# Rows of k turned from their 16-bit halves, and the state's product split into three

## The chip, the cores and the metric

The kernel runs on one core of a Trainium2 chip. The metric is the device time of one execution in microseconds.

## The reference, cut to what matters

```python
x = x + linear_attention(layernorm(x))     # B=4, S=2048, D=256, 16 heads of 16
x = x + moe(layernorm(x))                  # 8192 tokens, 8 experts of 512, 2 per token

def step(carry, qkv):                      # q, k are elu(.) + 1
    s, z = carry
    s = s + einsum('bhd,bhm->bhdm', k_i, v_i)
    z = z + k_i
    qs = einsum('bhd,bhdm->bhm', q_i, s)
    qz = einsum('bhd,bhd->bh', q_i, z)[..., None]
    return (s, z), qs / (qz + 1e-06)
```

The attention is causal and linear: a running state s (16 x 16 per head) and a running sum z of k. The kernel keeps z as a 17th column of s, by a column of ones in v.

## The kernel before

The attention part goes over 16 blocks of 128 positions, for the four sequences (b = 0 to 3) together. Each engine runs its own list, `body(0, c)`, once per step c. A step works on four blocks at different stages: block i = c is projected (`fr`), block s = c - 1 is attended (`bk`), block r = c - 2 is normed again and routed (`ro`), and the rows of block q = c - 3 are scattered into the experts' lists in DRAM (`sc`). The order within an engine's list is written by hand; engines meet only at semaphores. After step 18 come a tile table and the experts' tiles, which the diff doesn't touch.

For a block, ScalarE and GpSimd make the features of q and k (m = 0, 1 are q, m = 2, 3 are k): ScalarE reads the projection twice with Relu (`feature_in`), takes an exp (`feature_exp`), and GpSimd adds the two results into `qf` or `kf` in fp32 (`feature`). ScalarE then copies the sum to fp16 (`qk_high`) and GpSimd makes the rest in fp16 (`low`), so that `qkhl[:, t, 0:2]` holds the high halves and `qkhl[:, t, 2:4]` the low ones. SyncE's queue sends `qkhl` of q to DRAM (`send(0)`), loads it back in stacked form as `qst` with six transfers, sends k (`send(1)`), waits, and loads it back as `kst` with three. The next step's `scores(0, 0)` on TensorE waits for these (`stack_in`).

In the step of its attention, each b has four groups of scores (`scores(b, n)`, a mask product and two products of `kst` and `qst`). ScalarE takes each group from PSUM to fp16 (`score_hi`), and DVE the rest (`score_lo`). `attend(b)` on TensorE adds to `pO` the product of q with the state (fp32) and, for each of the 16 heads, three fp16 products with v, whose halves `vhl` come from ScalarE (`v_high`) and GpSimd (`v_low`). It then makes the state's increment in `pU`: the rows of k (128 positions by 128 features) times v, in fp32. DVE masks it (`state_part`), and GpSimd adds it to the state (`state_add`). The rows of k come from `k_rows(n)`, two sequences at a time: `kf` is transposed by TensorE into `pU`, and ScalarE copies it to `kn` (`kn_rows(n)`), early in the step.

`out_transpose(s, b)`, `out_hi` on ScalarE, `out_lo` on DVE and `out_project(s, b)` turn the attended rows and project them. On DVE `norm2_apply` of block r stands between `score_lo(1, 1)` and `out_lo(s, 0)`.

GpSimd's list has the features first, then `rstd` of the next block's norm, then eight scatters, two per b (`scatter(b)`, an indirect DMA each), among the four `state_add`s and `v_low`.

The single-buffered tiles here are `kf`, `qkhl` and `kn`; `v` and `vhl` have two buffers, by the parity of the block.

## Time and profile before

| | |
|---|---|
| median of 3 runs | 1037.3 us (1033.21 to 1037.56) |
| profiled execution | 1037.68 us, of it a span of 1035.9 us |
| mean granted clock of TensorE | 0.978 |
| busy in the span: PE, DVE, ACT, POOL | 958.0, 775.0, 661.3, 625.1 us |
| attention part | from the start to about 590 us |
| experts' tiles | from about 617 us to the end |

The profile comes from one execution. PE is TensorE's matmuls and PEld its weight loads, DVE is VectorE, ACT is ScalarE, POOL is GpSimd, and SPq is SyncE issuing transfers. The duration of a matmul is longer than the distance of its start from the next one's, since they overlap: the price of a matmul in a row of several is the distance. An fp32 product between two tiles that hold numbers stands as two records.

### The profile page before, as it was taken

The numbers are of one execution on the slowest core, as the hardware profiler recorded it, in microseconds if no ns is written. First come the engines' busy times: TensorE is split into PE (matmuls) and PEld (weight loads), VectorE is DVE, ScalarE is ACT, GpSimd is POOL, SyncE is SP. The second block draws the span as 40 slices with busy tenths as digits, with TensorE's granted clock in tenths as the row PEclk, the third lists the DMA queues.
The fourth block names the chain that finished last, engine by engine and source line by source line (L and its number), as shares of the span: only waits on it lengthen the run. The fifth ranks groups of instructions, "written<-read, shape, count | busy, mean of one in ns | idle before, by whom it ended". The sixth has DMA issues, their size and how long they took to land. (4 is left out here: it accounts for less than half of the span.)

```text
span 1035.9 us, 32081 instructions
## 1 busy us (share of the span) xinstructions
PE 958.0 (92%) x10124; PEld 776.6 (75%) x10125; DVE 775.0 (75%) x2208; ACT 661.3 (64%) x1298; POOL 625.1 (60%) x564
## 2 busy tenths in 40 slices
PE   6769999999999999999999869898999999999995
PEld 3547777777777777777777538687999999999994
DVE  5668889888988898889888667456666666666663
ACT  8657877887778777887784435444555555555552
POOL 2125666786778667877685463436655656565665
PEclk9989999999999999999999779999999999999998
DMA  5925996557755765566545563436555665555554
GB/s 158 206 60 115 296 195 169 126 163 190 171 131 160 186 170 136 163 180 174 132 139 131 204 211 62 69 67 90 90 95 88 98 98 88 98 87 97 89 95 51
DMA packets 126352, 137.98 MB, mean 133 GB/s; under 512 B 12400, under 2 KB 119408, under 8 KB 125616
## 3 DMA queue, kind: packets, MB, share of 16 engines
q1 hardware_dynamic: 98112, 99.32, 39.0%
q0 software_dynamic: 25680, 35.01, 18.9%
q10 hardware_dynamic: 2464, 2.38, 0.7%
q8 instruction: 59, 0.97, 0.4%
q14 instruction: 37, 0.30, 0.1%
HBM read 71.08 MB, written 65.60 MB: 132 GB/s over the span
## 5 line engine op out<-in xcount | busy, mean ns | idle before, releaser
L1771 POOL DMA_INDIRECT out<-yt,to_token x135 | 216.3, 1602 | 177.3 <-DMA out<-yt,to_token 77.1
L1187 DVE SCALAR_TENSOR_TENSOR ahl<-pS,ahl 128x512 f16<-128x512 f32 x240 | 161.6, 683 | 46.4 <-ACT ahl L910 43.8
L910 ACT ACTIVATE ahl<-pS 128x512 f16<-128x512 f32 x240 | 141.7, 603 | 63.3 <-PE pS L592 61.7
L1674 POOL DMA_INDIRECT expert_in<-xn,cur x128 | 128.8, 1006 | 38.6 <-issue 34.1
L1110 ACT ACTIVATE g<-pS,b1s 128x256 f32<-128x256 f32 (+1 forms) x140 | 57.3, 462 | 94.4 <-PE pS L507 94.4
L507 PE MATMUL pS<-gT,w1s 128*128 128x256 f16 (+1 forms) x840 | 97.1, 272 | 3.9 <-DVE gT L1584 2.8
L589 PE MATMUL pS<-cbs 128*128 128x512 bf16 x240 | 92.0, 383 | 6.7 <-DMA kst<-qk_parts 6.0
L507 PE MATMUL pF<-w2s,ghl 128*128 x816 | 95.3, 273 | 2.4 <-issue 1.6
L1591 DVE TENSOR_TENSOR ghl<-g,ghl 128x1024 f16<-128x1024 f32 (+1 forms) x68 | 83.0, 1221 | 19.1 <-ACT ghl L1135 19.1
L507 PE MATMUL pU<-w2s,ghl 128*128 x804 | 94.2, 273 | 1.8 <-issue 1.4
L507 PE MATMUL pF<-xT,was 128*128 128x512 f16 x384 | 93.0, 379 | 3.1 <-DVE xT L1192 2.6
L1636 POOL TENSOR_TENSOR rs<-ve,cfs 128x4 f32<-128x4 f32 x31 | 32.2, 1039 | 103.5 <-DVE ve L1157 103.4
L592 PE MATMUL pS<-qst,kst 96*128 96x256 f16 x480 | 92.9, 274 | 0.0
L507 PEld LDWEIGHTS pS<-gT,w1s 128*128 x840 | 80.8, 99 | 15.5 <-issue 5.0
L613 PEld LDWEIGHTS pO<-vhl,ahl 128*128 128x128 f16 x3072 | 85.5, 96 | 6.3 <-DVE ahl L1187 3.6
L613 PE MATMUL pO<-vhl,ahl 128*128 128x17 f16 x3072 | 87.4, 171 | 2.8 <-DVE ahl L1187 2.8
L507 PEld LDWEIGHTS pF<-w2s,ghl 128*128 128x128 f16 x816 | 79.3, 98 | 12.9 <-issue 3.4
L507 PEld LDWEIGHTS pU<-w2s,ghl 128*128 128x128 f16 x804 | 78.2, 98 | 12.5 <-issue 2.8
L1110 ACT ACTIVATE g<-pO,b1s 128x256 f32<-128x256 f32 (+1 forms) x72 | 29.1, 459 | 77.3 <-PE pO L507 77.3
L592 PEld LDWEIGHTS pS<-qst,kst 96*128 96x128 f16 x480 | 47.6, 99 | 34.9 <-issue 1.1
L1135 ACT ACTIVATE ghl<-g 128x1024 f16<-128x1024 f32 (+1 forms) x68 | 72.0, 1060 | 0.1
L1667 POOL TENSOR_TENSOR state<-state,ut 128x272 f32<-128x272 f32 x64 | 51.9, 810 | 30.6 <-DVE ut L1223 29.9
(209 smaller groups left out, 2232.8 us busy)
## 6 DMA issues: line engine op xcount, KB each, us to landing
xg<-expert_in SPq DMA_DIRECT2D x64, 260.0 KB, 3.1
qk_parts<-qkhl SPq DMA_DIRECT2D x32, 512.0 KB, 2.9
qst<-qk_parts SPq DMA_DIRECT2D x96, 128.0 KB
kst<-qk_parts SPq DMA_DIRECT2D x48, 256.0 KB
xs<-x SPq DMA_DIRECT2D x16, 512.0 KB
xr<-x SPq DMA_DIRECT2D x16, 512.0 KB, 4.9
out<-x SPq DMA_DIRECT2D x16, 512.0 KB, 3.3
w1raw<-w SPq DMA_DIRECT2D x16, 256.0 KB
```

The source lines that it names most:

```text
L507: mm = nc.tensor.matmul(out, lhs(a, k), rhs(b_, k), start=(t == 0 and not go_on), stop=(t == len(terms) - 1))
L589: nc.tensor.matmul(o[:], ident16, mask16, start=True, stop=False, skip_group_check=True)
L592: mm = nc.tensor.matmul(o[:, e * 2 * C:(e + 1) * 2 * C], kst[0:STACK, sp_, pr, b * C:(b + 1) * C], qst[0:STACK, sp_, pr, :, b * C:(b + 1) ...
L613: mm = nc.tensor.matmul(pO[:, h * VC:(h + 1) * VC], ahl[:, b % 2, a, h * C:(h + 1) * C], vhl[:, sp_, b_, b, h * VC:(h + 1) * VC], start=False,
L910: nc.scalar.activation(ahl[:, b % 2, 0, n * 4 * C:(n + 1) * 4 * C], score_bank(fr, n)[:], ACT.Relu).then_inc(sc_hi, 1)
L1110: nc.scalar.activation(g[:, p1, f, h * P:h * P + width], hidden[p1][f // 2][:, c0:c0 + width], ACT.Gelu, bias=b1s[:, bass.ds(e * FC + f, 1 ...
L1135: nc.scalar.activation(ghl[:, p1, 0, :, 0:n], g[:, p1, :, 0:n], ACT.Copy).then_inc(g_hi, 1)
L1187: V.scalar_tensor_tensor(ahl[:, b % 2, 1, cols], score_bank(fr, n)[:], 0.0, ahl[:, b % 2, 0, cols], ALU.max, ALU.subtract).then_inc(sc_lo, 1)
L1591: V.tensor_tensor(ghl[:, p1, 1, :, 0:n], g[:, p1, :, 0:n], ghl[:, p1, 0, :, 0:n], ALU.subtract).then_inc(g_lo, 1)
L1667: G.tensor_tensor(sb_, sb_, ut[:, b % 2], ALU.add).then_inc(state_new, 1)
L1674: G.indirect_dma_start(xg_dram, bass.IndirectOffsetOnAxis(ap=cur[:, qp, 2 * b + t:2 * b + t + 1], axis=0), xn2[:, qp, b], None).then_inc(s ...
L1771: G.indirect_dma_start(out, bass.IndirectOffsetOnAxis(ap=to_token[:, c % 2, s:s + 1], axis=0), yt[:, c % 2, s], None, compute_op=ALU.add). ...
```

## The change

The fp32 transposes of `kf` in `k_rows` become fp16 transposes of both halves in `qkhl`, against an fp16 identity, into `pU` seen as 1024 fp16 columns (`k_turned`); `kn` holds the two halves in fp16. The state's increment becomes three fp16 products, high by high, high by low and low by high, of `kn` with `vhl`. The waits follow: `k_rows` waits for the low halves; ScalarE's `qk_high(2)`, which overwrites `qkhl`, waits for `k_rows`, and GpSimd's `feature(2)` no longer does; `v_high` waits until the increments of the block two before are made, and `values` until that block's `v_low` is. In GpSimd's list, `state_add(2)`, `v_low` and `state_add(3)` go ahead of `scatter(2)` and `scatter(3)`.

```diff
--- before.py
+++ after.py
@@ -60,7 +60,7 @@
 PADS = 2 * (E + 1)
 C_TOKEN, C_END = C_PAD + PADS, C_PAD + PADS + STEPS * B
 BR = 32
-H_TRI, H_ONES, H_END = 0, 128, 256
+H_TRI, H_ONES, H_IDENT, H_END = 0, 128, 256, 384
 B_IDENT, B_MASK, B_BLOCK, B_END = 0, P, P + C, P + C + KC * HC * VC
 
 
@@ -80,7 +80,8 @@
     f[:, C_TOKEN:] = p[:, None] + (C * np.arange(STEPS)[:, None] + S * np.arange(B)).reshape(-1)
     h = np.zeros((P, H_END), np.float16)
     h[:, H_TRI:H_TRI + P] = p[:, None] < p
-    h[:, H_ONES:] = 1
+    h[:, H_ONES:H_IDENT] = 1
+    h[:, H_IDENT:] = np.eye(P)
     b = np.zeros((P, B_END), np.float32)
     b[:, B_IDENT:B_IDENT + P] = np.eye(P)
     b[:, B_MASK:B_MASK + C] = np.where(p[:, None] <= p, 0.0, -1e30)
@@ -149,7 +150,7 @@
         xT = sb("xT", [P, 2, KC, B * C], F16, att)
         et = sb("et", [P, 2, B * C], F32, att)
         lt = sb("lt", [P, 2, B * C], F32, att)
-        kn = sb("kn", [P, B, D], F32, att)
+        kn = sb("kn", [P, 2, B, D], F16, att)
         state = sb("state", [P, B, KC, HC * VC], F32, att)
         ut = sb("ut", [P, 2, KC * HC * VC], F32, att)
         rden = sb("rden", [P, 2, H], F32, att)
@@ -213,6 +214,8 @@
         ident = cfs[:, C_IDENT:C_IDENT + P]
         block_mask = cbs[:, B_BLOCK:B_END]
         ident16 = cbs[:, B_IDENT:B_IDENT + P]
+        ident_half = chs[:, H_IDENT:H_IDENT + P]
+        k_turned = pU[:].bitcast(F16).rearrange("p (a n) -> p a n", a=2)
         mask16 = cbs[:, B_MASK:B_MASK + C].unsqueeze(1).to_broadcast([P, 4, C])
 
         route_bank = lambda c, b: [pR, pS[0], pS[1], pF[0]][b] if c == STEPS + 1 else pR
@@ -564,15 +567,17 @@
                 def k_rows(n):
 
                     if n == 0:
-                        pe.wait_ge(qk_f, 4 * s + 4)
+                        pe.wait_ge(qk_lo, 4 * s + 4)
                         if not first_s:
                             pe.wait_ge(ut_done, 4 * s)
                     else:
                         pe.wait_ge(kn_done, 2 * s + 1)
-                    for b in (2 * n, 2 * n + 1):
-                        for k in range(KC):
-                            c0 = (b % 2) * D + k * P
-                            mm = nc.tensor.transpose(pU[:, c0:c0 + P], kf[:, k, b * C:(b + 1) * C], ident)
+                    for a in range(2):
+                        for b in (2 * n, 2 * n + 1):
+                            for k in range(KC):
+                                c0 = (b % 2) * D + k * P
+                                mm = nc.tensor.transpose(k_turned[:, a, c0:c0 + P], qkhl[:, 1, a * KC + k, b * C:(b + 1) * C],
+                                                         ident_half)
                     mm.then_inc(kn_ps, 1)
 
                 def scores(b, n):
@@ -619,8 +624,8 @@
                     if not (first_s and b == 0):
                         pe.wait_ge(ut_done, g)
                     for k in range(KC):
-                        mm = nc.tensor.matmul(pU[:, k * HC * VC:(k + 1) * HC * VC], kn[:, b, k * P:(k + 1) * P],
-                                              v[:, sp_, b, k * HC:(k + 1) * HC].rearrange("p h c -> p (h c)"), start=True, stop=True)
+                        mm = split3(pU[:, k * HC * VC:(k + 1) * HC * VC], lambda a, _: kn[:, a, b, k * P:(k + 1) * P],
+                                    lambda a, _: vhl[:, sp_, a, b, k * HC * VC:(k + 1) * HC * VC], 1)
                     mm.then_inc(u_ps, 1)
 
                 def out_transpose(s, b):
@@ -899,7 +904,8 @@
                     if c >= 2:
 
                         act.wait_ge(u_ps, 4 * s)
-                    nc.scalar.activation(kn[:, 2 * n:2 * n + 2].rearrange("p b d -> p (b d)"), pU[:], ACT.Copy).then_inc(kn_done, 1)
+                    nc.scalar.activation(kn[:, :, 2 * n:2 * n + 2].rearrange("p a b d -> p a (b d)"), k_turned,
+                                         ACT.Copy).then_inc(kn_done, 1)
 
                 def score_hi(b, n):
                     g = 16 * s + 4 * b + n
@@ -937,13 +943,16 @@
                     act.wait_ge(qk_f, 4 * i + m + 1)
                     if c >= 1:
                         act.wait_ge(q_out if m < 2 else k_out, 16 * i)
+                    if c >= 1 and m == 2:
+
+                        act.wait_ge(kn_ps, 2 * i)
                     nc.scalar.activation(qkhl[:, m // 2, m % KC], feature_rows(m, par), ACT.Copy).then_inc(qk_hi, 1)
 
                 def v_high(i=i):
                     par = 0 if c == 1 and front else c % 2
                     act.wait_ge(v_done, 2 * i + 2)
                     if c >= 2:
-                        act.wait_ge(o_ps, 4 * (i - 1))
+                        act.wait_ge(u_ps, 4 * (i - 1))
                     nc.scalar.activation(vhl[:, par, 0].rearrange("p b n -> p (b n)"),
                                          v[:, par].rearrange("p b h c -> p (b h c)"), ACT.Copy).then_inc(v_hi, 1)
 
@@ -1244,7 +1253,7 @@
                 def values(n):
                     dve.wait_ge(v_ps, 2 * i + 1 + n)
                     if c >= 2 and n == 0:
-                        dve.wait_ge(u_ps, 4 * (i - 1))
+                        dve.wait_ge(v_lo, i - 1)
                     V.scalar_tensor_tensor(v[:, par, 2 * n:2 * n + 2, :, 0:HD],
                                            pF[n][:].rearrange("p (b h c) -> p b h c", b=2, h=H), 1.0 / WS,
                                            bvs[:].rearrange("p (h c) -> p h c", h=H).unsqueeze(1).to_broadcast([P, 2, H, HD]),
@@ -1312,9 +1321,6 @@
                 def feature(m):
                     dve.wait_ge(qk_neg, 8 * i + 2 * m + 2)
                     dve.wait_ge(qk_lin, 4 * i + m + 1)
-                    if c == 1 and m == 2:
-
-                        dve.wait_ge(kn_ps, 2)
                     V.tensor_tensor(feature_rows(m, par), et[:, m % 2], lt[:, m % 2], ALU.add).then_inc(qk_f, 1)
 
                 def low(m):
@@ -1650,9 +1656,6 @@
                     if c >= 2 and m == 0:
 
                         pool.wait_ge(o_ps, 4 * (i - 1))
-                    if c >= 1 and m == 2:
-
-                        pool.wait_ge(kn_ps, 2 * i)
                     G.tensor_tensor(feature_rows(m, par), et[:, m % 2], lt[:, m % 2], ALU.add).then_inc(qk_f, 1)
 
                 def low(m):
@@ -1712,16 +1715,15 @@
                     state_add(1)
                 if sc:
                     scatter(1)
+                if bk:
+                    state_add(2)
+                if fr or c == 1:
+                    v_low()
+                if bk:
+                    state_add(3)
                 if sc:
                     scatter(2)
-                if bk:
-                    state_add(2)
-                if sc:
                     scatter(3)
-                if fr or c == 1:
-                    v_low()
-                if bk:
-                    state_add(3)
                 if c == 2:
 
                     pool.wait_ge(pads_set, 4)
```

TensorE, from the middle of a step: the second half of `k_rows`, two groups of scores, the second product of a projection, then `attend(0)`. Before:

```order
L575 MATMUL pU<-cfs,kf 128x128 x4
L589 MATMUL pS<-cbs 128x512
L592 MATMUL pS<-qst,kst 128x256 x2
L507 MATMUL pF<-xT,was 128x512 x6
L607 MATMUL pO<-state,qf 128x136 x2
L613 MATMUL pO<-vhl,ahl 128x17 x48
L622 MATMUL pU<-v,kn 128x136 x2
```

And of the change:

```order
L579 MATMUL pU<-chs,qkhl 128x128 x8
L594 MATMUL pS<-cbs 128x512
L597 MATMUL pS<-qst,kst 128x256 x2
L510 MATMUL pF<-xT,was 128x512 x6
L612 MATMUL pO<-state,qf 128x136 x2
L618 MATMUL pO<-vhl,ahl 128x17 x48
L510 MATMUL pU<-vhl,kn 128x136 x6
```

Nothing moves; four transposes become eight, and two products of the state become six.

GpSimd, from the `rstd` after a step's features to the first feature of the next step. Before:

```order
L1636 TENSOR_TENSOR rs<-ve,cfs 128x4 [waits ln1_ve]
L1674 DMA expert_in<-xn,cur 69632x260 [waits slot_done]
L1674 DMA expert_in<-xn,cur 69632x260
L1667 TENSOR_TENSOR state<-state,ut 128x272 [waits o_ps,ut_done]
L1674 DMA expert_in<-xn,cur 69632x260 x4
L1667 TENSOR_TENSOR state<-state,ut 128x272 [waits o_ps,ut_done]
L1674 DMA expert_in<-xn,cur 69632x260 x2
L1680 TENSOR_TENSOR vhl<-v,vhl 128x1088 [waits v_hi]
L1667 TENSOR_TENSOR state<-state,ut 128x272 [waits o_ps,ut_done]
L1656 TENSOR_TENSOR qf<-et,lt 128x512 [waits o_ps,qk_lin,qk_neg]
```

And of the change:

```order
L1642 TENSOR_TENSOR rs<-ve,cfs 128x4 [waits ln1_ve]
L1677 DMA expert_in<-xn,cur 69632x260 [waits slot_done]
L1677 DMA expert_in<-xn,cur 69632x260
L1670 TENSOR_TENSOR state<-state,ut 128x272 [waits o_ps,ut_done]
L1677 DMA expert_in<-xn,cur 69632x260 x2
L1670 TENSOR_TENSOR state<-state,ut 128x272 [waits o_ps,ut_done]
L1683 TENSOR_TENSOR vhl<-v,vhl 128x1088 [waits v_hi]
L1670 TENSOR_TENSOR state<-state,ut 128x272 [waits o_ps,ut_done]
L1677 DMA expert_in<-xn,cur 69632x260 x4
L1659 TENSOR_TENSOR qf<-et,lt 128x512 [waits o_ps,qk_lin,qk_neg]
```

The last four scatters moved behind two additions to the state and `v_low`, and stand right ahead of the next step's features.

## Rows read from the trace of the kernel before

**Rows 1.** Busy time in a stretch, each engine with its instructions, clock, DMA share, GB/s.

```profile
73.50:556.00 482.50, 463.65 (x5643) 363.23 (x5642) 425.87 (x1297) 375.21 (x748) 347.69 (x316) 1.00 0.65 167
```

**Rows 2.** Waits of PE, 60 to 560 us: total us, times, longest.

```profile
PE pA L641 <- DVE aT L1228: 13.3, 15, 0.9
PE pS L589 <- DMA kst<-qk_parts: 5.7, 7, 1.4
```

**Rows 3.** Timeline of PE, one step: start us, us, what, idle before it.

```profile
315.42 0.39 PE L589 MATMUL pS<-cbs 128*128 128x512 bf16 x1 [0.54 <-DMA kst<-qk_parts]
...
316.52 0.60 PE L575 MATMUL pU<-cfs,kf 128*128 128x128 f32 x4
...
324.23 1.37 PE L613 MATMUL pO<-vhl,ahl 128*128 128x17 f16 x48
325.45 0.71 PE L622 MATMUL pU<-v,kn 128*128 128x136 f32 x4
326.00 0.38 PE L589 MATMUL pS<-cbs 128*128 128x512 bf16 x1
...
330.15 0.28 PE L641 MATMUL pA<-boh,chs 64*128 64x256 f16 x1 [0.94 <-DVE aT L1228]
...
335.47 1.47 PE L507 MATMUL pF<-was,xT 128*128 128x256 f16 x12
```

**Rows 4.** Timeline of ACT in the same step.

```profile
317.30 0.62 ACT L902 ACTIVATE kn<-pU 128x512 f32<-128x512 f32 x1
...
323.61 0.61 ACT L902 ACTIVATE kn<-pU 128x512 f32<-128x512 f32 x1
...
326.64 0.60 ACT L910 ACTIVATE ahl<-pS 128x512 f16<-128x512 f32 x1 [0.26 <-PE pS L592]
327.13 0.72 ACT L930 ACTIVATE et<-et,cfs 128x512 f32<-128x512 f32 x1
```

**Rows 5.** Timeline of POOL, end of the step before and this step.

```profile
312.90 0.96 POOL L1674 DMA_INDIRECT expert_in<-xn,cur  x1 [0.30 <-issue]
...
318.35 2.27 POOL L1680 TENSOR_TENSOR vhl<-v,vhl 128x1088 f16<-128x1088 f32 x1
...
327.92 1.55 POOL L1656 TENSOR_TENSOR kf<-et,lt 128x512 f32<-128x512 f32 x1 [1.40 <-ACT et L930]
329.44 1.34 POOL L1660 TENSOR_TENSOR qkhl<-qf,qkhl 128x512 f16<-128x512 f32 x1
```

**Rows 6.** Timeline of SyncE's queue, transfers as issued.

```profile
138.21 1.29 SPq L427 DMA_DIRECT2D kst<-qk_parts  x3
...
308.40 1.32 SPq L427 DMA_DIRECT2D kst<-qk_parts  x3
...
330.84 0.37 SPq L409 DMA_DIRECT2D qk_parts<-qkhl  x1
...
343.15 1.45 SPq L427 DMA_DIRECT2D kst<-qk_parts  x3
```

**Rows 7.** Timeline of PE, start of another step.

```profile
144.02 0.39 PE L589 MATMUL pS<-cbs 128*128 128x512 bf16 x1 [1.37 <-DMA kst<-qk_parts]
```

**Rows 8.** Groups by form, 60 to 560 us: busy us, mean ns of one, idle before.

```profile
L902 ACT ACTIVATE kn<-pU 128x512 f32<-128x512 f32 x29 | 18.0, 621 | 0.0
...
L956 ACT ACTIVATE xn2T<-pR 128x256 f32<-128x256 f32 x56 | 22.1, 394 | 0.6
```

**Rows 9.** Timeline of DVE in the step of rows 3.

```profile
327.27 0.69 DVE L1187 SCALAR_TENSOR_TENSOR ahl<-pS,ahl 128x512 f16<-128x512 f32 x1 [0.36 <-ACT ahl L910]
327.87 1.89 DVE L1200 SCALAR_TENSOR_TENSOR xn<-x,mv,rs 128x256 f32<-128x256 f32 x2
329.68 0.41 DVE L1228 TENSOR_TENSOR aT<-pA,aT 128x256 f16<-128x256 f32 x1
```

**Rows 10.** Timeline of POOL, end of step 16 and start of step 17.

```profile
588.59 0.75 POOL L1667 TENSOR_TENSOR state<-state,ut 128x272 f32<-128x272 f32 x1 [2.17 <-DVE ut L1223]
...
595.51 1.04 POOL L1636 TENSOR_TENSOR rs<-ve,cfs 128x4 f32<-128x4 f32 x1
```

More of the change, by code:

```diff
@@ L1714, in body @@
                     scatter(1)
-                if sc:
-                    scatter(2)
                 if bk:
                     state_add(2)
-                if sc:
-                    scatter(3)
                 if fr or c == 1:
@@ L1724, in body @@
                     state_add(3)
+                if sc:
+                    scatter(2)
+                    scatter(3)
                 if c == 2:
```

## The prediction

> **What bounds the kernel now.** I read the stretches first, then the grouped waits of TensorE, then one block engine by engine. The attention part, 73.5 to 556 us, holds 14 full steps of `body`; TensorE is busy for 463.65 of 482.50 us at a granted clock of 1.00 [rows 1], so one step takes 482.5 / 14 = 34.46 us and the matmul engine looks like the bound. But it waits for two things only: in every step for `aT` ahead of `out_project(s, 0)`, 0.9 us (15 waits, 13.3 us), and in seven steps for the stacked k rows ahead of `scores(0, 0)` (5.7 us) [rows 2]. Both are ends of chains that start at the same event, so I follow them from there.
>
> Call S the start of `scores(0, 0)`: S = 315.42 in the step shown, after a wait for the `kst` transfer [rows 3]. Two chains leave S.
>
> The PE chain: S to the `out_project(s, 0)` that waits 0.94 us for DVE at 330.15 [rows 3] is 14.73 us. A step without a wait for `kst` takes the mean less those waits, 34.46 - 5.7 / 14 = 34.05 us, so 19.3 us of matmuls follow, up to the next step's `scores(0, 0)`. In all 34.05 us.
>
> The transfer chain: S, then ScalarE's queue (which has no idle time from `kn_rows(0)` at 317.30 to the 0.26 us ahead of `score_hi(1, 1)` at 326.64 [rows 4]), `feature_exp(2)` at 327.13, GpSimd's `feature(2)` at 327.92, which had been waiting 1.40 us for it, `low(1)`, which ends at 329.44 + 1.34 = 330.78 [rows 5], and `send` of q at 330.84; k is sent behind q's loads, and the `kst` loads are issued at 343.15 [rows 6]. From S that is 27.73 us. The loads issued at 308.40 let PE start at 315.42 [rows 3, 6]: 7.02 us more. Sum 34.75 us, so this chain, not PE's work, sets the steps in which PE waits at L589. Its last link varies: 5.81 us in the step of 144.02 [rows 6, 7]; the mean of the chain is near the mean step, 34.5 us.
>
> **The change part by part.**
>
> *The state's product on PE.* One L622 pair of products is 4 fp32 records; it starts at 325.45 and the next work at 326.00, 0.55 us [rows 3]. It becomes 6 fp16 products of 136 columns. Twelve fp16 products of 256 columns took 1.47 us with the last one's 0.27, so one starts every 0.109 us, 0.43 ns a column [rows 3, 8]; 136 columns are 0.058 us, six are 0.35. Saved: 0.20 us per `attend`, 0.80 per step, 12.8 us in 64. The nearest row for a floor is L613, 48 products of 17 columns in 1.37 us, 0.025 each [rows 3]: a weight load of 16-bit data fits beneath 0.058.
>
> *The transposes.* Before, 4 fp32 transposes per `k_rows` take 0.60 us with the last one's 0.27, so they start 0.11 apart [rows 3]. After, 8 of 16 bits. No row has such a transpose; the column rate gives 128 x 0.43 = 0.055 us, so 8 cost 0.44, the same. The bounds: nothing saved or lost at 0.055, and 0.11 each (the price of the fp32 ones) would add 0.44 per `k_rows`, 0.9 per step. I take 0: the 16-bit matmul rows run at one column per 0.43 ns without exception.
>
> *`kn_rows` on ScalarE.* The copy goes from 512 to 1024 elements a partition. PSUM copies of 256 and 512 elements take 394 and 621 ns [rows 8], 0.89 ns an element, so 512 more are 0.45 us, twice per step. From below the extra cost is nothing (if 16-bit elements went two at a time), from above it is the whole second copy, 0.62. I take 0.45, as the two rows differ by element count alone and the ACT rows with 16-bit outputs are no faster (L910, 0.60 for 512 [rows 4]). The Trainium skill, "ScalarE: Activation LUTs", Step-by-step, says that throughput is 1 element per cycle whatever the function, fp32 and bf16 alike, 0.833 ns each; by that figure the two copies would add 0.85 us per step instead of 0.91, and the rest of the sum stays.
>
> Where this goes: both copies sit in the stretch of ScalarE's queue that has no idle time, ahead of everything on both chains. `score_hi(1, 1)` had 0.26 us of slack [rows 4], so it and `feature_exp(2)` are 0.91 - 0.26 = 0.65 us late. GpSimd waited for that exp, so `feature(2)`, `low(1)`, both sends and the `kst` loads are 0.65 late too: the transfer chain becomes 0.65 longer. DVE's `score_lo(1, 1)` at 327.27 follows `score_hi(1, 1)` (0.36 idle before it), `norm2_apply` and `out_lo(s, 0)` at 329.68 are queued behind it without idle time [rows 9], so PE's wait of 0.94 us grows: the engine resumes 0.65 later, while the 0.2 us it saved in `attend(0)` only lengthens the wait. PE then wins 0.2 in each of three `attend`s; DVE's queue is dense near `scores(3, 2)` and `(3, 3)`, so I count half of these 0.6 us. PE chain: 34.05 + 0.65 - 0.3 = 34.4.
>
> *GpSimd's order.* `state_add(2)`, `v_low`, `state_add(3)` go ahead of the last four scatters. The same instructions, so GpSimd reaches `feature(0)` at the same time, and the 1.40 us ahead of `feature(2)` [rows 5] covers small slips. `v_low` starts near 313.4 (312.6, 0.3 ahead of the scatter at 312.90, and 0.8 of `state_add`) in place of 318.35 [rows 5]; its reader is `attend(0)`, whose products with v start at 324.23 [rows 3], so nothing was late there. If ScalarE's `v_high` were later than that, the four scatters queued behind `v_low` wait with it, then `feature(0)`; the same cover serves. For the `kst` transfer the scatters of pairs 2 and 3 (issued from 312.90 [rows 5]) leave its window of 308.40 to 315.42. A scatter's packets leave a few us after its issue, so it is mostly those of pairs 0 and 1 that share that window, and they stay: I take no relief. From above, relief is 7.02 - 5.81 = 1.2 us [rows 3, 6, 7].
>
> *The waits.* `k_rows` now waits for `low(3)` in place of `feature(3)`; that must precede even the `kst` loads, issued 7 us ahead of it. `qk_high(2)` on ScalarE waits for `k_rows(1)`, which PE has done before 324.23, while `feature(2)` ends at 327.92 + 1.55 [rows 3, 5]. `values` and `v_high` wait for work of the step before. All nothing. Were one late, ScalarE's whole queue would wait.
>
> *The end of the attention part.* In step 16 `state_add(3)` runs at 588.59 when DVE releases it [rows 10]; by the code all four of the last scatters went before it, in time in which GpSimd would have waited. Now they follow it, 4 x 1.26 = 5.1 us (1.26 is 0.96 and the 0.30 between two [rows 5]), then the two of `scatter(0)`, 2.5 more, then the `rstd` that now starts at 595.51 [rows 10]: 589.4 + 7.6 = 597.0, 1.4 us late. That `rstd` heads the router's last pass and the tile table. Step 16 has idle time on ScalarE and keeps perhaps 0.5 us of PE's saving. The first steps have the longer copies on a dense ScalarE queue too, at most 0.9 us; I take 0.4, as a long wait for the first-layer weights lies behind them.
>
> **Sum.** Seven steps that wait for `kst`: 7 x 0.65 = 4.55. Seven that don't, and have some slack: between the PE chain's 0.35 and 0.65, I take 0.45, 3.15. End 1.4, start 0.4, step 16 -0.5. Together 9.0 us on the profiled execution's 1037.68 (span 1035.9 and 1.8 around it): 1046.7. That execution lies 0.4 above the median of the runs, 1037.3, so against it 1046.3; I say 1046.
>
> **The rivals.**
> 1. *PE's saving counts, the change is faster.* For it: PE is 96% busy in [rows 1]. It needs the transfer chain to shrink by more than the copies add: relief above 0.65 us per step, from the moved scatters. With the full 1.2 us the chain is 34.5 + 0.65 - 1.2 = 33.95 and PE's chain 34.4 becomes the bound; only if ScalarE's delay also vanished (16-bit reads at double speed) would a step be 34.05 - 0.8 = 33.25, 1.2 less than now, and the time 1037 - 17 = 1020. With half of that, 1029. Against it: two things must come together. The point from which it decides is the `kn` copy below 0.75 us together with `kst` landing within 6 us. 0.12.
> 2. *The two cancel.* Relief of about 0.5 us in `kst`'s landing, or a cheaper copy alone: steps stay between 34.3 and 34.6, end and start add 1 to 2: 1036 to 1042. For it: the landing time does vary by 1.2 us. 0.27.
> 3. *Slower by more.* 16-bit transposes at 0.11 each put 0.9 us on PE, half of it ahead of the wait, and `kst`, now later, meets the loads of the next `x`: up to 0.4 per step more, 6 us: 1052. 0.10.
> The forecast itself holds 0.51.
>
> **The numbers.** 0.5% (5.2 us) is about what a measurement of this kernel can tell from no change. Slower by over 0.5%: the forecast and rival 3, 0.61; same 0.27; faster 0.12. The range leaves out the faster case and the outer part of rival 3: 1036 to 1051. The forecast's own range is 1042 to 1050.
>
> **What would show it.** `kn<-pU` at about 1.07 us; six products of the state within 0.35 us; `send` of q 16.1 us after S in place of 15.42; PE's wait at `out_project(s, 0)` at 1.7 to 1.8 us in place of 0.94; the wait for `kst` present in most steps; `kst` landing as long after its issue as now. The forecast is wrong if that `kst` link shrinks to below 6.4 us, or if `score_hi(1, 1)` isn't later against S.

## The result, and the profile after

The change takes 1046.96 us (median of 10 runs, 1041.88 to 1051.71) beside 1037.43 us for the kernel before (10 runs on the same chip, 1032.91 to 1039.84): a ratio of 1.0103, 95% interval 1.008 to 1.0126. The forecast was 1046. The total is near, and it was put together from wrong pieces whose errors cancel, as the rows below show: that it came out is luck in part.

The profiled execution of the change took 1041.51 us (span 1039.7, clock 0.977), the fastest of its twelve recorded executions, which go up to 1051.71 and have mean clocks of 0.970 to 0.978. So its span shows where time goes, and the medians say how much: 5 us of the change's median stand in no trace. First the stretches (columns as in [rows 1]; the third from the end is the granted clock):

```profile
73.50:556.00 482.50, 457.31 (x5855) 349.92 (x5851) 421.03 (x1293) 383.56 (x745) 343.43 (x310) 1.00 0.64 166
575.00:600.00 25.00, 15.11 (x182) 10.05 (x180) 13.06 (x55) 8.66 (x15) 8.25 (x9) 0.85 0.71 270
600.00:640.00 40.00, 30.04 (x175) 20.81 (x176) 25.95 (x95) 14.89 (x27) 19.11 (x17) 0.71 0.34 109
```

The last two stretches of the kernel before:

```profile
575.00:600.00 25.00, 20.91 (x198) 14.36 (x196) 15.95 (x59) 9.97 (x18) 12.34 (x13) 0.76 0.68 263
600.00:640.00 40.00, 31.31 (x210) 21.77 (x211) 26.28 (x101) 16.56 (x29) 18.52 (x17) 0.83 0.39 119
```

In the steps TensorE is busy for 6.3 us less than in [rows 1], as meant, ScalarE for 8.4 us more. What the table cannot say is at which end of the attention part the time is lost. Three rows of TensorE's timeline bound the parts: `scores(0, 0)` of steps 2 and 15, and the first product of the first experts' tile. Of the change:

```profile
72.14 0.38 PE L594 MATMUL pS<-cbs 128*128 128x512 bf16 x1
...
522.79 0.39 PE L594 MATMUL pS<-cbs 128*128 128x512 bf16 x1
...
627.73 0.39 PE L510 MATMUL pS<-gT,w1s 128*128 128x256 f16 x1 [0.30 <-DVE gT L1590]
```

And of the kernel before:

```profile
73.52 0.38 PE L589 MATMUL pS<-cbs 128*128 128x512 bf16 x1
...
521.78 0.38 PE L589 MATMUL pS<-cbs 128*128 128x512 bf16 x1
...
620.71 0.39 PE L507 MATMUL pS<-gT,w1s 128*128 128x256 f16 x1 [1.03 <-DVE gT L1584]
```

| stretch | before | change | difference |
|---|---|---|---|
| start to step 2 | 73.52 | 72.14 | -1.4 |
| 13 steps, 2 to 15 | 448.26 (34.48 each) | 450.65 (34.67 each) | +2.4 |
| step 15 to the first tile, the handover | 98.93 | 104.94 | +6.0 |
| first tile to the end of the span | 415.2 | 412.0 | -3.2 |

The handover costs most. The last line is no gain of the change: in the thirteen kernels profiled here this stretch takes 412.0 to 415.7 us whatever the order or the copy, and nothing here explains it. Without those 3.2 us the profiled execution would stand at 1044.7.

Of the +2.4 us of the steps, about 1.2, by an estimate, is one event of this execution: in step 8 TensorE waited 1.86 us for `kst` up to 280.50, and its granted clock was at the lower level from 281.9 to 285.2 us, so that the send of q left 17.06 us after that step's S, in the other steps about 15.84. The kernel before has no such stretch in its steps, and its longest wait there is 1.37 us. In the second profile of the change the clock did not fall, behind a wait of 1.76 us, and the steps are as long (34.68).

**The handover.** GpSimd's timeline of the change at the end of step 16 and the start of 17; it answers to [rows 10]:

```profile
586.07 0.76 POOL L1670 TENSOR_TENSOR state<-state,ut 128x272 f32<-128x272 f32 x1 [4.39 <-DVE ut L1232]
586.98 0.99 POOL L1677 DMA_INDIRECT expert_in<-xn,cur  x1
...
592.07 0.96 POOL L1677 DMA_INDIRECT expert_in<-xn,cur  x1 [0.30 <-issue]
600.19 0.96 POOL L1677 DMA_INDIRECT expert_in<-xn,cur  x1 [7.16 <-issue]
601.17 1.04 POOL L1642 TENSOR_TENSOR rs<-ve,cfs 128x4 f32<-128x4 f32 x1
```

The same stretch of the kernel before:

```profile
585.45 0.97 POOL L1674 DMA_INDIRECT expert_in<-xn,cur  x1 [0.30 <-issue]
...
591.33 0.98 POOL L1674 DMA_INDIRECT expert_in<-xn,cur  x1 [1.99 <-DVE cur L1303]
594.52 0.96 POOL L1674 DMA_INDIRECT expert_in<-xn,cur  x1 [2.21 <-issue]
```

The four late scatters are issued from 586.98, the first of `scatter(0)` is at 592.07, and then GpSimd stands for 7.16 us ahead of the second; before it stood there too, for 2.21. The `rstd` is behind it. Its input `ve` was there long before, by DVE's timeline of the change:

```profile
590.97 0.16 DVE L1166 TENSOR_REDUCE ve<-mv 128x4 f32<-128x8 f32 x1
```

So `rstd` starts 10.0 us after its input (601.17 - 591.13). Before, `ve` was made at 594.32 to 594.48 and `rstd` started at 595.51, 1.0 us later:

```profile
594.32 0.16 DVE L1157 TENSOR_REDUCE ve<-mv 128x4 f32<-128x8 f32 x1
```

What keeps GpSimd? The transfers by queue (packets, MB, share of 16 engines; q1 is SyncE's queue with the `w2raw` and `b2s` loads, q0 GpSimd's), in the change from 587 to 591 (GpSimd's has no row there), and from 591 to 598.2:

```profile
q1 hardware_dynamic: 240, 1.70, 101.8%
...
q1 hardware_dynamic: 609, 2.02, 76.3%
q0 software_dynamic: 239, 0.67, 23.2%
```

The first four scatters are issued from 586.98 to 590.79 and move nothing up to 591, while the loads fill the engines. 239 of the 240 recorded packets of the five pass between 591 and 598.2, and GpSimd goes on at 600.19. From the issue at 586.98 to the first packet at 591.13 it is 4.15 us; for the scatter of 574.96, with no load beside it, it is 1.55. The kernel before has the same delay, 4.5 us from the scatter of 584.16 to its first packet at 588.62, but its GpSimd waits for DVE meanwhile. The chain that ended last names the rest of the way in this execution: GpSimd's fourteen remaining scatters in a row, the landing of one of the last, the load of the first tile's rows.

```profile
593.03 7.16 issue
...
618.65 0.96 POOL expert_in L1677
619.91 1.02 DMA expert_in<-xn,cur
621.48 3.45 DMA xg<-expert_in
625.07 1.10 PE pR L821 x4
```

This is not the only way to the first tile. In the kernel before, and in experiments 1, 4, 5 and 7, the chain is followed back only to ScalarE's first activation for the experts (617.85 before). By the code it waits for the lists and for ScalarE's transfers of padding rows, which stand behind the router; the last of them is issued at 620.97 us in the change and at 614.09 in the kernel before. So this way is as late as the other. TensorE is busy for 15.11 of the 25 us from 575 to 600 in place of 20.91, and the granted clock from 600 to 640 us is 0.71 in place of 0.83, a mix of its two levels, 1.2 and 2.4 GHz.

**A step.** Waits of TensorE in the change, 60 to 560 us, answering to [rows 2]:

```profile
PE pA L646 <- DVE aT L1237: 18.2, 15, 1.3
PE pS L594 <- DMA kst<-qk_parts: 7.1, 9, 1.9
```

TensorE's timeline of the same step as [rows 3], which starts at S = 316.10 here:

```profile
316.10 0.39 PE L594 MATMUL pS<-cbs 128*128 128x512 bf16 x1 [0.29 <-DMA kst<-qk_parts]
...
317.20 0.61 PE L579 MATMUL pU<-chs,qkhl 128*128 128x128 f16 x8
317.65 0.18 PE L672 MATMUL pR<-cnt,chs 128*128 128x32 f16 x1
...
326.17 0.52 PE L510 MATMUL pU<-vhl,kn 128*128 128x136 f16 x6
326.53 0.38 PE L594 MATMUL pS<-cbs 128*128 128x512 bf16 x1
...
331.25 0.28 PE L646 MATMUL pA<-boh,chs 64*128 64x256 f16 x1 [1.31 <-DVE aT L1237]
```

Eight transposes take 0.45 us and six products 0.36, both as forecast. ScalarE's timeline of that step, answering to [rows 4], with a few rows more:

```profile
317.98 1.04 ACT L907 ACTIVATE kn<-pU 128x1024 f16<-128x1024 f16 x1
318.89 0.86 ACT L981 ACTIVATE one_exp<-mx 128x1 f32<-128x1 f32 x4
...
327.08 0.77 ACT L931 ACTIVATE lt<-pF,linb 128x512 f32<-128x512 f32 x1
327.65 0.69 ACT L916 ACTIVATE ahl<-pS 128x512 f16<-128x512 f32 x1
```

And two rows of the kernel before that [rows 4] left out:

```profile
317.78 0.86 ACT L972 ACTIVATE one_exp<-mx 128x1 f32<-128x1 f32 x4
...
325.65 0.72 ACT L925 ACTIVATE lt<-pF,linb 128x512 f32<-128x512 f32 x1
```

A copy occupies the queue for the distance to the next start: 0.91 us (318.89 - 317.98) in place of 0.48 (317.78 - 317.30). The forecast had +0.45 each, right. But `score_hi(1, 1)` is only 0.33 us later against S: 327.65 - 316.10 = 11.55, before 326.64 - 315.42 = 11.22. The slack ahead of it was larger than the 0.26 that the row gave. `lt` at 325.65 was followed at 326.64, a distance of 0.99, where the same instruction without a wait has 0.57 (327.65 - 327.08): 0.42 us of slack. Recorded durations on ScalarE overlap the next instruction (0.77 recorded at 327.08, 0.57 of distance), so the idle time in brackets is short by the overlap. SyncE's queue in the change, the same step, answering to [rows 6]:

```profile
331.94 0.37 SPq L412 DMA_DIRECT2D qk_parts<-qkhl  x1
```

The send of q leaves 15.84 us after S, before 15.42. That is +0.42, where 0.65 was forecast.

### The profile page after: what moved, and what is told of

Read it like the earlier page. It is cut to its first block, busy times and chain, and to the rows that moved or that the text cites. A ratio compares the mean times of both kernels' runs of the same rounds, so it can differ in the third digit from the quotient of the medians.

```text
span 1039.7 us, 32593 instructions
## 1 busy us (share of the span) xinstructions
PE 948.9 (91%) x10380; PEld 762.2 (73%) x10381; DVE 772.3 (74%) x2208; ACT 673.2 (65%) x1298; POOL 626.6 (60%) x564
## 4 chain that ended last, share of the span: by engine, by line
PE 40%; DMA 20%; ACT 17%; issue 9%; POOL 5%; DVE 5%; SPq 4%; POOLq 0%; DVEq 0%; ACTq 0%
DMA qk_parts<-qkhl 9%; PE pF L510 8%; PE pU L510 7%; PE pS L510 7%; DMA out<-yt,to_token 5%; PE pA L510 5%; DMA kst<-qk_parts 5%; ACT ahl L916 4%; PE pO L510 3%; ACT kn L907 3%; SPq L435 3%; ACT et L930 3%; ACT et L936 2%; PE pO L618 2%; POOL expert_in L1677 2%
## 5 line engine op out<-in xcount | busy, mean ns | idle before, releaser
L916 ACT ACTIVATE ahl<-pS 128x512 f16<-128x512 f32 x240 | 146.9, 631 | 53.3 <-PE pS L597 51.1
L510 PE MATMUL pF<-w2s,ghl 128*128 x816 | 95.2, 273 | 2.3 <-issue 1.5
L1642 POOL TENSOR_TENSOR rs<-ve,cfs 128x4 f32<-128x4 f32 x31 | 32.2, 1039 | 96.7 <-DVE ve L1166 96.4
L510 PEld LDWEIGHTS pF<-w2s,ghl 128*128 128x128 f16 x816 | 79.5, 98 | 12.7 <-issue 3.3
```

What stands on the lines that cost most here:

```text
L510: mm = nc.tensor.matmul(out, lhs(a, k), rhs(b_, k), start=(t == 0 and not go_on), stop=(t == len(terms) - 1))
L916: nc.scalar.activation(ahl[:, b % 2, 0, n * 4 * C:(n + 1) * 4 * C], score_bank(fr, n)[:], ACT.Relu).then_inc(sc_hi, 1)
```

## The experiments

All are timed in rounds against the kernel before, on one of four chips each; its median there lies between 1034.25 and 1036.43 us, and the ratio is not that of the medians. The steps and the handover are read in each trace as in the three rows above; S to the send of q is the median of the steps 2 to 15.

| run | median us | ratio, 95% interval | step us | S to send | handover us | wait ahead of the 2nd `scatter(0)` of step 17 |
|---|---|---|---|---|---|---|
| before | | | 34.48 | 15.42 | 98.9 | 2.21 |
| the change again | 1047.7 | 1.0125 (1.0094 to 1.0156) | 34.68 | 15.83 | 105.1 | 7.20 |
| 1 order only | 1043.65 | 1.0066 (1.0039 to 1.0093) | 34.56 | 15.42 | 104.8 | 6.72 |
| 2 old order | 1039.08 | 1.0025 (1.0002 to 1.0049) | 34.59 | 15.83 | 101.6 | 2.21 |
| 3 last step old | 1036.34 | 1.0019 (0.9996 to 1.0043) | 34.60 | 15.84 | 96.8 | 2.21 |
| 4 high copy only | 1037.46 | 1.0015 (0.9989 to 1.0041) | 34.32 | 15.29 | 107.0 | 7.20 |
| 5 late turn | 1047.17 | 1.0098 (1.0065 to 1.0131) | 34.45 | 15.27 | 111.9 | 7.25 |
| 6 late turn, last step old | 1036.90 | 1.0008 (0.9984 to 1.0031) | 34.40 | 15.32 | 102.3 | 2.21 |
| 7 rstd first | 1041.93 | 1.0058 (1.0032 to 1.0084) | 34.64 | 15.84 | 103.4 | 5.40 |
| 8 late loads | 1043.46 | 1.0067 (1.0031 to 1.0104) | 34.96 | 15.84 | 103.1 | 2.27 |
| 9 last step old, rstd first | 1035.69 | 1.0008 (0.9975 to 1.0041) | 34.64 | 15.85 | 95.2 | 1.58 |
| 10 before, rstd first | 1036.99 | 0.9998 (0.9968 to 1.0029) | 34.45 | 15.42 | 99.1 | 1.58 |
| 11 late turn, last step old, rstd first | 1035.04 | 0.9997 (0.9972 to 1.0022) | 34.28 | 15.34 | 96.0 | 1.58 |

One profile per kernel stands behind the last four columns. A profiled execution lies up to 6 us from its kernel's median, so the ratios decide and the columns say where.

**The change again**, the file of the change unedited.

> The changed kernel once more, for a second profile. Its one profile so far, 1041.5 us, is the fastest of its executions, whose median is 1047. Theory A (the spread of the changed kernel sits in the handover between the attention part and the tiles, where GpSimd stood for 7.16 us ahead of a scatter): about 1047, and where the profile is slower than 1041.5, the rstd of step 17 starts later, its distance from the S of step 15 above the 78.4 us of the first profile, while the attention steps stay at 34.7 us. Theory B (the spread sits in the attention steps, in the k transfer): the mean step is above 34.8 us and the handover as before.

It took 1047.7 us, ratio 1.0125. Step, handover and wait come out within 0.2 us of the first profile, and the long wait is not a chance of one execution. But this profile too fell on an execution of 1041.51 us, 6 below the median, so it decides neither theory on the spread: where the slower executions spend their time isn't shown. The two profiles of slower executions with this order, those of experiments 4 and 5, have the longest handovers (107.0 and 111.9), which hints at theory A.

**1. Order only.** The kernel before with the new order of GpSimd's list, in every step.

```diff
                 if sc:
                     scatter(1)
+                if bk:
+                    state_add(2)
+                if fr or c == 1:
+                    v_low()
+                if bk:
+                    state_add(3)
                 if sc:
                     scatter(2)
-                if bk:
-                    state_add(2)
-                if sc:
                     scatter(3)
-                if fr or c == 1:
-                    v_low()
-                if bk:
-                    state_add(3)
```

> The kernel before with GpSimd's new order alone. Theory A (the late scatters of step 16 cost at the handover, the steps are slower only by the longer copies): steps as before, 34.5 us, S to the send of q 15.42 us, GpSimd's rstd of step 17 some 5 us later against the S of step 15 than before (73.7 us); 1041 to 1044 us. Theory C (the order is harmless, the split costs everything): 1037.5 us.

The order alone costs 0.66%, 6.8 us, with the copies and products of the kernel before. The step rises by 0.08, about 1 us over 13, the handover by 5.8. GpSimd's timeline at the handover, to set beside [rows 10]:

```profile
599.98 0.95 POOL L1674 DMA_INDIRECT expert_in<-xn,cur  x1 [6.72 <-issue]
```

**2. Old order.** The change without the edit of experiment 1: wide copies, fp16 transposes, three products, GpSimd's list as before.

> The changed kernel with GpSimd's old order. Theory A: S to the send of q stays at 15.84 us and the handover is that of before (rstd of step 17 about 73.5 us after the S of step 15); 1038 to 1042 us. Theory C: 1047 us.

Ratio 1.0025: 2.6 us for all the rest of the change. With the order's 6.8 that is 9.4, and the change has 1.0103 x 1037.4 - 1037.4 = 10.7. The two parts add up within the intervals.

**3. Last step old.** The change, with the old order in step 16 alone.

```diff
+                if c == STEPS:
+                    scatter(2)
+                    state_add(2)
+                    scatter(3)
+                    state_add(3)
+                else:
+                    ...
```

> The changed kernel with the old order in step 16 alone; steps 3 to 15 keep the last four scatters at their end. Theory A: like e2, within 1 us, 1038 to 1042. Theory D (the new order costs in every step, by its scatters' packets beside other transfers): 1045 to 1047, and e2 well below it.

The order of four instructions in one step brings 1.0125 down to 1.0019, about 11 us with 4 to either side, in kernels timed on the same chip. In the profile the wait is 2.21 us again, and `rstd` starts 72.0 us after S of step 15 in place of 78.4:

```profile
595.02 0.96 POOL L1677 DMA_INDIRECT expert_in<-xn,cur  x1 [2.21 <-issue]
596.01 1.04 POOL L1642 TENSOR_TENSOR rs<-ve,cfs 128x4 f32<-128x4 f32 x1
```

It isn't told apart from experiment 2 (1.0025), so the order costs next to nothing in the steps before, where the features behind the scatters have their cover.

**4. High copy only.** The change with ScalarE copying the high half alone, 512 elements; the third product reads the high half too, so the low halves of k are left out of the state.

```diff
-                    nc.scalar.activation(kn[:, :, 2 * n:2 * n + 2].rearrange("p a b d -> p a (b d)"), k_turned,
+                    nc.scalar.activation(kn[:, 0, 2 * n:2 * n + 2].rearrange("p b d -> p (b d)"), k_turned[:, 0],
...
-    ... lambda a, _: kn[:, a, b, k * P:(k + 1) * P],
+    ... lambda a, _: kn[:, 0, b, k * P:(k + 1) * P],
```

> The changed kernel with only the high halves copied to kn (512 elements instead of 1024), the high halves used in the place of the low ones too: the products, transposes and order are those of the change, the numbers of the state's low part are left out. Theory A (ScalarE's longer copies lengthen both chains from S): S to the send of q falls from 15.84 back to 15.4 us, S to out_project from 15.15 to 14.7, a step by 0.3 to 0.4 us, the whole by 4 to 6 us: 1041 to 1043. Rival (ScalarE's copies are hidden): 1047 and 15.84.

The copy of 512 16-bit elements has a record of 0.64 us and the next start comes 0.48 us after its own, like the fp32 copy of before:

```profile
316.55 0.64 ACT L907 ACTIVATE kn<-pU 128x512 f16<-128x512 f16 x1
317.03 0.88 ACT L981 ACTIVATE one_exp<-mx 128x1 f32<-128x1 f32 x4
```

S to send falls from 15.84 to 15.29, the step from 34.67 to 34.32, 4.5 us over 13. That is 0.16 below the kernel before, the size in which the cheaper products show once ScalarE is out of the way. The widened copy is the cost inside the steps, by a change of it alone. The total fell by more than that, though GpSimd's order and its wait of 7.20 us are still there: 1.0015 is 9 to 11 us below the change, at least 5 by the intervals, where theory A had 4 to 6. The profile, of the slowest of its twelve executions (1043.22), does not show where the rest lies. It shows a handover 2 us longer, and experts' tiles of 414.9 us, as long as in the other kernels. Nor do experiments 3 and 4 add up: each alone takes back about the whole loss.

**5. Late turn.** The change, with the second `k_rows` after `scores(1, 2)` and the second copy after `feature(3)` in steps 2 to 15, behind the chain that sends q. Two waits of TensorE's that follow from it are left out here.

```diff
-                if turn_k:
+                if turn_k and not 2 <= c < STEPS:
                     k_rows(1)
...
                     scores(1, 2)
+                    if turn_k and 2 <= c < STEPS:
+                        k_rows(1)
                     scores(1, 3)
...
                     feature(3)
+                    if turn_k and 2 <= c < STEPS:
+                        kn_rows(1)
                     qk_high(2)
```

> The changed kernel with the second half of the k rows turned later: k_rows(1) after scores(1, 2), its copy after feature(3), in steps 2 to 15. Every operation is kept. Theory A: one copy of 0.9 us leaves the dense stretch of ScalarE ahead of feature_exp(2), so S to the send of q is 15.0 to 15.3 us, below the 15.42 of the kernel before, and a step 34.1 to 34.4: 1039 to 1043, the handover as in the change. Rival (the copy on the chain doesn't matter): 1047. Theory E (a later k_rows makes qk_high(2) and the send of k late): the time from the send of q to the kst loads grows above 12.5 us.

S to send falls to 15.27 and TensorE's waits for `aT` from 18.2 us to 7.2, but 25 new waits, for DVE's `score_lo`, take their place:

```profile
PE pS L596 <- DVE ahl L1202: 9.1, 25, 0.5
PE pA L648 <- DVE aT L1243: 7.2, 15, 0.5
```

The step gains 0.2 us, 3 in 13. The total does not show it: 1.0098, with a median of 1047.17 from six executions where theory A had 1039 to 1043. The profiled one is the slowest of the six (1050.25), and its handover takes 7 us more; whether that holds for the others isn't shown. From the send of q to the `kst` loads it is 12.1 us, as in the change, so theory E is out.

**6. Late turn, last step old.** Experiments 3 and 5 together; the text calls experiment 5 e6.

> e6 with GpSimd's old order in step 16. Theory A: both repairs add, 1032 to 1037, as fast as the kernel before or faster. Rival: one of the two brings nothing and it is at 1041 or above.

1.0008: again the order in step 16 decides, by 9 us (1.0098 to 1.0008). From experiment 3 it isn't told apart.

**7. rstd first.** The change, with the last block's `rstd` ahead of `scatter(0)` in step 17. The wait stays, but `rstd` no longer stands behind it.

```diff
-                if c == STEPS + 1:
-                    scatter(0)
                 if ro:
                     rstd(r, ve2, rs2, ln2_ve, ln2_rs)
+                if c == STEPS + 1:
+                    scatter(0)
```

> The change, with the last block's rstd ahead of scatter(0) in GpSimd's list of step 17. In the change the rstd starts at 601.17, behind a wait of 7.16 us ahead of the second scatter(0); here it should start right behind the scatters of step 16, near 593.2, 8 us earlier. Theory A (the wait costs time because the router's last pass is behind it, by way of the rstd): norm, router and lists come 8 us earlier, the time falls by 4 to 8 us, to 1039 to 1043. Theory B (the wait costs time because it holds up GpSimd's row of fourteen scatters, issued 1.27 us apart up to 621, and the first tile's rows are loaded when the last has landed): the last scatter comes no earlier, at 620 to 622, and the time stays at 1045 to 1048.

```profile
593.05 1.04 POOL L1642 TENSOR_TENSOR rs<-ve,cfs 128x4 f32<-128x4 f32 x1
...
600.74 3.01 POOL L1677 DMA_INDIRECT expert_in<-xn,cur  x1 [5.40 <-issue]
```

`rstd` starts at 593.05, 8 us earlier. The time falls from 1.0103 and 1.0125 to 1.0058, some 5 to 7 us, in the range of theory A. The handover in the profile is only 1.5 us shorter, and the last scatter comes at 622.4, as theory B said. DVE's norm shows why 8 us earlier for `rstd` gives so little. In the change:

```profile
602.25 1.67 DVE L1209 SCALAR_TENSOR_TENSOR xn<-x,mv,rs 128x256 f32<-128x256 f32 x4 [11.07 <-POOL rs L1642]
```

And here:

```profile
599.03 1.67 DVE L1209 SCALAR_TENSOR_TENSOR xn<-x,mv,rs 128x256 f32<-128x256 f32 x4 [6.75 <-DMA expert_in<-xn,cur]
```

`norm2_apply` also waits until the scatters of step 16 have landed, whose rows it overwrites. With `rstd` out of the way that wait holds it to 599.03, only 3.2 us earlier. Against the S of step 15 the norm starts after 77.0 us, in the change after 79.5 and in the kernel before after 74.8. So two things hold the router, GpSimd's wait and the landing of the late scatters, and this edit lifts the first alone. Both theories hold in part. What is left, 1.0058 against 1.0019 of experiment 3, has the size of 4 us.

**8. Late loads.** The change, with 3 of the 5 MB of loads held until that `rstd`.

```diff
-                        sp.wait_ge(*((sc_ps, 16 * STEPS) if n < W2Q // 2 else (o_ps, 4 * STEPS)))
+                        sp.wait_ge(*((sc_ps, 16 * STEPS) if n < W2Q // 2 else (ln2_rs, STEPS)))
```

> The change, with the last two of the four w2raw loads and the b2s load (3 MB of 5) held on SyncE's queue until the last block's rstd is made. If the wait of 7.16 us ahead of the second scatter(0) of step 17 comes from these transfers, which slow the five scatters issued from 587 us: it falls to 1 to 3 us, these scatters' packets are through by 594 to 596 in place of 598, the rstd starts at 594 to 597, and the time is 1039 to 1044 unless the late loads cost as much at the experts' first tiles. If the wait belongs to five scatters in a row, whatever runs beside them: it stays at 6.5 to 7.5 us and the time at 1045 to 1050.

GpSimd's timeline, with its five scatters in a row:

```profile
595.30 0.98 POOL L1677 DMA_INDIRECT expert_in<-xn,cur  x1 [0.15 <-issue]
...
603.62 0.96 POOL L1677 DMA_INDIRECT expert_in<-xn,cur  x1 [2.27 <-issue]
```

And its transfers from 595.3 to 602 us:

```profile
q0 software_dynamic: 202, 0.57, 23.9%
q1 hardware_dynamic: 35, 0.16, 5.6%
```

The `x` transfer behind the loads on SyncE's queue is held with them. The wait falls from 7.16 to 2.27 us with the same scatters in the same order: the excess comes from the held transfers, and the 2.2 us are there without them. The first packet passes at 596.86, 1.56 us after its scatter's issue. The Trainium skill, "DMA: Bandwidth & Descriptors", SWDGE vs HWDGE vs iDMA, says that each transfer engine has sixteen internal queues and goes round-robin between those fed by GpSimd and those fed by the other engines. By that rule the scatters' packets would be expected among those of the loads as soon as they pass without loads, 1.55 us after the issue. From 591 to 598.2 the trace of the change agrees, with both queues side by side (76.3% and 23.2%); from 587 to 591 it shows none of their packets, and the rule gives no reason for these 2.6 us more. As a kernel it is no remedy: 1.0067, as the loads now stand before the experts' tiles (transfer share 0.60 from 600 to 640 us, in the change 0.34). Its step of 34.96 us, 0.3 above the change's, is one step of 38.6 us: TensorE waited 3.30 us for `kst` up to 283.21, and its granted clock was at the lower level from 282.5 to 289.2. Why `kst` was late there isn't shown.

**9. Last step old, rstd first.** Experiments 3 and 7 together.

> The change with the old order in step 16 alone (as in the third experiment) and the rstd ahead of scatter(0) in step 17. Theory A: the rstd starts near 590.5 to 592 in place of 596.0, as soon as its input is there, and the time falls from 1036.3 by 2 to 4 us, to 1032 to 1034. Theory B: the last scatter comes as before (611 to 613), the first tile starts no earlier, time 1035.5 to 1038.

`rstd` starts as soon as its input is there (591.32, after 4.48 us of idle time for DVE's `ve`), the handover is the shortest of all, 95.2, and the median 1035.69, at the lower end of theory B. The ratio, 1.0008, isn't told apart from experiment 3, so the gain of theory A did not show.

**10. Before, rstd first.** The control.

> The kernel before with only the rstd ahead of scatter(0) in step 17, the control for the one before. Theory A: 2 to 3 us faster than before. Theory B: within 1 us of before.

0.9998: nothing. With `rstd` 1.0 us after its input in the kernel before there was little to win; the first `scatter(0)` and those behind it come later in its place (the last at 618.7, before at 616.8).

**11. Late turn, last step old, rstd first.** Experiments 6 and 7 together, as the version most likely to beat both kernels.

> The late turn with the old order in step 16 (a step of 34.40 us, 0.2 below that of the third experiment) and the rstd ahead of scatter(0) in step 17. If what the two edits showed apart adds up: step 34.40, the first tile 1 to 2 us earlier than in the late-turn kernel, 1034 to 1036. If the handover is bound elsewhere in it (its step 16 starts with the late turn of step 15 behind it): 1036 to 1037.5, no difference from before.

It has the shortest step, 34.28, and a handover of 96.0. It beats the change by 1%, and isn't told apart from the kernel before (0.9997, 0.9972 to 1.0022).

## Why the total was right and its parts were not

**TensorE's terms: right.** 0.36 us for the six products (0.35), 0.45 for eight transposes (0.44). Rival 3, transposes at 0.11 each, is out.

**The copy: right in price, wrong in effect.** 1.067 us (median of 29; 1.07 forecast). The step of the prediction that failed is "`score_hi(1, 1)` had 0.26 us of slack": by the distances of the starts it had 0.42. The delay of the chain is 0.42 us at the send (0.65), TensorE's wait at `out_project(s, 0)` 1.31 (1.7 to 1.8). The wait for `kst` shows in 9 steps of 15 (7 before), just over half. The link from the first `kst` load to the next S, 7.02 us in the prediction, is 6.39 in the same step of the change. Its mean over the steps 3 to 15 went from 6.71 to 6.40 us (6.56 in the second profile of the change, 6.53 with the old order). The prediction took no relief and called itself wrong below 6.4: it stands at that edge, and 0.15 to 0.3 us of relief are part of why the steps lost less.

**The sum over the steps: too large.** 7.7 us were forecast for fourteen steps; thirteen took 2.4 more in the profiled pair, and experiment 2 puts all but the order at 2.6 (0.2 to 5.1). Besides the slack and the relief, a step that doesn't wait for `kst` loses nothing (34.0 us on average in both profiles): the 0.42 ahead of `out_project(s, 0)` is paid back by the three products behind it, 3 x 0.19 = 0.6, of which the prediction had counted half. The start, +0.4, did not show (72.14 against 73.52).

**The end: too small, and this is the step that fails most.** "Now they follow it, 4 x 1.26 = 5.1 us ... 1.4 us late." The issue times were right (586.98 to 593.03 for five). What it left out: it priced a scatter by its issue alone, and took GpSimd's progress behind it for granted. Behind these scatters GpSimd stood 5 us longer, by the loads SyncE had issued at 580 to 585 (experiment 8), and `rstd` was behind. It also left out that the norm waits for these scatters to land (experiment 7). The term was 1.4; experiment 1 gives the order 6.8 (4.0 to 9.6), of it about 1 in the steps of its profile, and experiment 3 takes back 11. Steps 5 us too large and an end about 5 us too small make a total that is right by luck. "The same instructions, so GpSimd reaches `feature(0)` at the same time" holds for the steps and fails in step 16, where no features follow and `rstd` takes their place.

Step 16 itself was kinder than the -0.5 forecast: `state_add(3)` came 63.3 us after S of step 15 (586.07 - 522.79) in place of 66.8 (588.59 - 521.78). In experiment 3, with the old order kept, it came after 65.3 us, so 1.5 of these 3.5 us stand without the new order. They offset the 1.5 us by which its thirteen steps are longer than before. How much of it is the granted clock, 0.85 against 0.76 from 575 to 600 us, and how much the cheaper products, no run here separates.

**Of the rivals**, the faster one is out: it needed a cheaper copy or an earlier `kst`, and had neither in that size. The second, "the two cancel", gives the time of the change without its order in step 16, but for another reason than the one it named. The forecast's mechanism, ScalarE's copies on the chain, is shown by experiment 4; the handover, which the prediction named and sized at a fifth of the 6.8 us of experiment 1, is shown by experiments 1 and 3. How the loss of 10.7 us divides between them isn't: the copy is worth 2.6 us with the old order (experiment 2, with all else of the split), 4.5 in the steps of experiment 4 and 9 to 11 in its total.

**Open.** Why GpSimd waits at least 2.2 us ahead of the 114th of its 128 scatters in every kernel with `scatter(0)` first (1.58 with `rstd` first and the old order), and why the excess falls at this scatter and not at the four in front. It is not simply that the packets issued so far must have passed: in the kernel before GpSimd went on at 594.52, and the packets of the scatter of 591.33 passed from 595.58. Where the change's median has its 5 us more than both its profiles, and where experiment 4 gains the 5 to 7 us more than its steps say, isn't known. Also the 412 to 415.7 us of the experts' part, and how much of the handover's loss is TensorE at its lower clock and how much is the delay itself.

## What to carry to other kernels

Where an order is the same in every step, read its last step by itself: what follows there is different work, and the cover of the steps is gone. A scatter behind large loads can cost its issuing engine more than its issue, so put short work that others wait for ahead of it, and ask what waits for it to land. Slack in a dense queue is read from the distance of starts against that of the same instruction without a wait, not from the idle time alone.

## What was unexpected of the hardware

Scatters issued by GpSimd beside 5 MB of loads moved their first packet 4.15 us after the issue (586.98 to 591.13), and in the kernel before 4.5 (584.16 to 588.62); with no load beside them it was 1.55. With 3 MB of the loads held back, 202 packets passed within the 6.7 us from 595.30, the first issue. GpSimd itself stood, at one place, until 2 us after these packets (600.19 against 598.2). In or right behind a wait of TensorE of 1.86 us the granted clock fell for 3.3 us, and with one of 3.30 us for 6.7, but with waits of 1.85 us (experiment 2, at 280.8) and 2.84 us (experiment 10, at 144.7) it did not. And single executions of the change differ by up to 10 us (1041.51 to 1051.71), with mean clocks of 0.970 to 0.978.
